# The last gate product and the member products of a graph layer's routing, moved to a turning bank

### Which function is being tuned?

```python
scores = xf @ gate_w + gate_b
scores = scores.at[:, :K_SHARED].set(NEG_INF)      # K_SHARED = 1
probs = jax.nn.softmax(scores, axis=-1)
topv, topi = jax.lax.top_k(probs, K_ROUTE)         # K_ROUTE = 3
combine = combine.at[jnp.arange(T)[:, None], topi].add(topv)
combine = combine.at[:, :K_SHARED].add(1.0)
h = jnp.einsum('td,edh->eth', xf, fc1_w) + fc1_b[:, None, :]
h = jax.nn.gelu(h, approximate=False)
h = (h - mu) * jax.lax.rsqrt(var + LN_EPS) * ln_w[:, None, :] + ln_b[:, None, :]
y = jnp.einsum('eth,ehd->etd', h, fc2_w) + fc2_b[:, None, :]
out = jnp.einsum('te,etd->td', combine, y)
```

### What was edited?

The last tile's gate scores and the two member products no longer use the output banks 6 and 7 but bank 5, the third turning bank; the two member products share it, in columns of their own. Before them TensorE waits until ScalarE has read the turned hidden rows out of that bank (`v_scaled`). The member products move into the first product of block 2, ahead of its fifth slice of six; TensorE waits for the readers of bank 5 only ahead of the next turning of hidden rows. On VectorE the membership moves ahead of block 2's subtraction (`hidden_low(2)`), and the slots ahead of block 2's normalisation.

```diff
--- before.py
+++ after.py
@@ -387,9 +387,8 @@
         two("x2", 3, (6, 7))
         two("gnn", 4, (6, 7))
         two("x2", 4, (6, 7))
-        groups([("gate", 1)], [7])
-        groups([("cnt", 0)], [6])
-        groups([("pos", 0)], [7])
+        groups([("gate", 1)], [5])
+        groups([("places", 0)], [5])
 
         full = [sem(f"full{b}") for b in range(8)]
         free = [sem(f"free{b}") for b in range(8)]
@@ -1278,12 +1277,10 @@
 
             def take_places():
 
-                ps = read(dve, ("cnt", 0))
-                emptied(dve.tensor_copy(total[:, :, :], ps[:, 0:NT * E].rearrange("p (i e) -> p i e", e=E)), ("cnt", 0))
-                ps = read(dve, ("pos", 0))
-                emptied(dve.tensor_copy(pos[:, :, :], ps[0:TP, 0:NT * E].rearrange("p (i e) -> p i e", e=E)), ("pos", 0))
-                taken(dve, ("cnt", 0))
-                taken(dve, ("pos", 0))
+                ps = read(dve, ("places", 0))
+                dve.tensor_copy(total[:, :, :], ps[:, 0:NT * E].rearrange("p (i e) -> p i e", e=E))
+                emptied(dve.tensor_copy(pos[:, :, :], ps[0:TP, NT * E:2 * NT * E].rearrange("p (i e) -> p i e", e=E)), ("places", 0))
+                taken(dve, ("places", 0))
                 for i in range(1, NT):
                     link(dve.tensor_tensor(total[:, i, :], total[:, i, :], total[:, i - 1, :], ALU.add))
                 link(dve.tensor_tensor(pos[:, 1:NT, :], pos[:, 1:NT, :], total[0:TP, 0:NT - 1, :], ALU.add))
@@ -1349,13 +1346,13 @@
             x_low(2)
             split_lo(dve, True, 0, range(5, C))
             probabilities()
+            members()
 
             hidden_low(2)
-            members()
             take_places()
+            slots()
             normalise(2)
             x_low(3)
-            slots()
 
             hidden_low(3)
             normalise(3)
@@ -1983,13 +1980,12 @@
             def places():
 
                 pe.wait_ge(member_ok, 1)
-                pe.wait_ge(y_ok, 2)
-                ps = fill(pe, ("cnt", 0))
-                filled(pe.matmul(ps[:, 0:NT * E], onesb[:, :], member[:, :, :].rearrange("p i e -> p (i e)"),
-                                 start=True, stop=True), ("cnt", 0))
-                ps = fill(pe, ("pos", 0))
-                filled(pe.matmul(ps[0:TP, 0:NT * E], prefix[:, 0:TP], member[:, :, :].rearrange("p i e -> p (i e)"),
-                                 start=True, stop=True), ("pos", 0))
+                pe.wait_ge(v_scaled, 2)
+                ps = fill(pe, ("places", 0))
+                pe.matmul(ps[:, 0:NT * E], onesb[:, :], member[:, :, :].rearrange("p i e -> p (i e)"),
+                          start=True, stop=True)
+                filled(pe.matmul(ps[0:TP, NT * E:2 * NT * E], prefix[:, 0:TP], member[:, :, :].rearrange("p i e -> p (i e)"),
+                                 start=True, stop=True), ("places", 0))
 
             for s in range(2):
                 taken(pe, ("gnn", 2, s))
@@ -2016,15 +2012,18 @@
                     out_bias().then_inc(biased, 1)
                 fc2(j, e_before)
 
+            def last_gate():
+
+                pe.wait_ge(v_scaled, 1)
+                gate(4)
+
             taken(pe, ("gate", 0))
-            turn_and_enter(1, 0, {3: lambda: turn_xn2(4), 5: lambda: gate(4)})
+            turn_and_enter(1, 0, {3: lambda: turn_xn2(4), 5: last_gate})
+            leave(1, 0)
             taken(pe, ("gate", 1))
-            leave(1, 0)
-            turn_and_enter(2, 0)
-            places()
-            taken(pe, ("cnt", 0))
-            taken(pe, ("pos", 0))
+            turn_and_enter(2, 0, {4: places})
             leave(2, 0)
+            taken(pe, ("places", 0))
             turn_and_enter(3, 0)
             leave(3, 0)
             pe.wait_ge(btab_ok, 1)
```

### What does the profiler show before the change?

How to read it: one execution, slowest core, us unless ns; L and a number is a source line. 1 busy time by engine, 2 the same in 40 slices (tenths; PEclk the granted TensorE clock), 3 DMA queues, 4 the chain that set the end, 5 groups by cost and what they waited for, 6 DMA issues and landing times.

```text
span 1185.8 us, 20975 instructions
## 1 busy us (share of the span) xinstructions
PE 1137.8 (96%) x6492; PEld 1008.3 (85%) x6493; DVE 755.9 (64%) x1154; ACT 657.0 (55%) x1040; POOL 500.4 (42%) x392
## 2 busy tenths in 40 slices
PE   6999999999989999999999999999999999999985
PEld 5999998788565778889999998888899989998874
DVE  7951644464687475425965975747775896666973
ACT  3222674264400163346786685857877868387953
POOL 1388888788702000442543531313443452123621
PEclk9999999999999999999999999999999999999988
DMA  9030005421200230156596575565786968378933
GB/s 307 27 92 2 3 2 127 126 84 25 75 1 24 97 120 14 27 169 206 207 347 240 201 267 176 185 217 200 286 297 224 351 208 320 102 258 310 357 94 98
DMA packets 62960, 191.85 MB, mean 162 GB/s; under 512 B 13867, under 2 KB 15206, under 8 KB 62916
## 3 DMA queue, kind: packets, MB, share of 16 engines
q1 hardware_dynamic: 51188, 173.01, 39.8%
q0 software_dynamic: 11728, 18.27, 8.8%
HBM read 178.81 MB, written 15.16 MB: 164 GB/s over the span
## 4 chain that ended last, share of the span: by engine, by line
PE 59%; POOL 19%; DVE 8%; issue 7%; DMA 3%; ACT 2%; ACTq 1%; DVEq 1%; SPq 0%; POOLq 0%
PE banks L1976 25%; PE banks L1956 23%; POOL edge_dram L737 18%; PE banks L1878 3%; PE banks L1926 3%; PE banks L1919 2%; PE banks L1856 1%; PE banks L1933 1%; DMA w2raw<-in_L_ffn_fc_w 1%; DVE oh L981 1%; PE banks L1840 1%; DVE w1lo L535 1%; DVE w2lo L535 1%; DVE erun L918 1%; ACT hid L1544 1%
## 5 line engine op out<-in xcount | busy, mean ns | idle before, releaser
L737 POOL DMA_INDIRECT edge_dram<-epair,eslot x165 | 220.3, 1335 | 92.6 <-issue 92.6
L814 POOL DMA_INDIRECT out<-ysb,sidx x27 | 119.6, 4431 | 203.6 <-issue 197.0
L522 ACT ACTIVATE w2hi<-w2raw 128x1536 fp32r<-128x1536 f32 x96 | 139.2, 1483 | 90.4 <-DMA w2raw<-in_L_ffn_fc_w 80.5
L535 DVE TENSOR_TENSOR w2lo<-w2raw,w2hi 128x1536 fp32r<-128x1536 f32 x96 | 164.3, 1753 | 21.2 <-ACT w2hi L522 18.4
L1976 PE MATMUL banks<-w2hi,hthi 128*128 128x384 f32 x624 | 162.6, 341 | 0.9 <-DVE htlo L1230 0.9
L1976 PE MATMUL banks<-w2lo,hthi 128*128 128x384 f32 x624 | 160.3, 338 | 0.0
L1976 PE MATMUL banks<-w2hi,htlo 128*128 128x384 f32 x624 | 159.8, 337 | 0.0
L522 ACT ACTIVATE w1hi<-w1raw 128x1536 fp32r<-128x1536 f32 x96 | 137.5, 1497 | 27.9 <-DMA w1raw<-in_L_ffn_fc_w 25.2
L535 DVE TENSOR_TENSOR w1lo<-w1raw,w1hi 128x1536 fp32r<-128x1536 f32 x80 | 141.4, 1830 | 0.0
L1956 PE MATMUL banks<-w1hi,xthi 128*128 128x512 f32 x486 | 139.5, 395 | 1.7 <-POOL w1lo L535 1.7
L1956 PE MATMUL banks<-w1lo,xthi 128*128 128x512 f32 x486 | 136.6, 389 | 0.0
(11 more groups left out here) (345 smaller groups left out, 1856.3 us busy)
## 6 DMA issues: line engine op xcount, KB each, us to landing
w1raw<-in_L_ffn_fc_w SPq DMA_DIRECT2D x96, 768.0 KB, 6.4
w2raw<-in_L_ffn_fc_w SPq DMA_DIRECT2D x96, 768.0 KB, 6.3
xs<-in_x SPq DMA_DIRECT2D x10, 336.0 KB
edge_dram<-epair,eslot POOLq DMA_INDIRECT x165, 2.6
wg<-in_L_gnn_W SPq DMA_DIRECT2D x1, 2304.0 KB, 12.9
wv<-in_L_mix_W_qkv SPq DMA_DIRECT2D x1, 2304.0 KB, 13.7
wk<-in_L_mix_W_qkv SPq DMA_DIRECT2D x1, 2304.0 KB, 17.6
wq<-in_L_mix_W_qkv SPq DMA_DIRECT2D x1, 2304.0 KB, 9.1
```

The costliest lines, as they stand in the source:

```text
L522: act.activation(unit(w2hi if second else w1hi, second, u), unit(w2raw if second else w1raw, second, u), ACT.Copy).then_inc(w2_hi if secon ...
L535: eng.tensor_tensor(unit(w2lo if second else w1lo, second, u), unit(w2raw if second else w1raw, second, u), unit(w2hi if second else w1hi, ...
L737: pool.indirect_dma_start(out=edge_dram, out_offset=bass.IndirectOffsetOnAxis(ap=eslot[:, k:k + 1], axis=0), in_=epair[:, k, :].bitcast(I3 ...
L814: pool.indirect_dma_start(out=out, out_offset=bass.IndirectOffsetOnAxis(ap=sidx[:, 0:1], axis=0), in_=ysb[:, :], in_offset=None, bounds_ch ...
```

### How long did it take before?

| what | value |
|---|---|
| time, median of 3 runs | 1186.57 us (1184.13 to 1187.35) |
| the profiled execution, its span | 1185.8 us |
| TensorE busy | 1137.8 us, 96% of the span |
| VectorE busy | 755.9 us, 64% |
| ScalarE busy | 657.0 us, 55% |
| GpSimd busy | 500.4 us, 42% |
| share of the chain that ended last, `fc2` products (L1976) | 25% |
| the same, `fc1` products (L1956) | 23% |
| mean granted TensorE clock | 0.985 of full |
| `fc2` of block 1, a piece of the chain | 14.27 us |

### What was expected?

TensorE's chain of products bounds the kernel from the first expert block on; 2.4 us standing + 3.5 tails - 0.2 handing over = 5.7 us, so 1186.6 - 5.7 = 1180.9 us, 8 times in 10 between 1178.6 and 1184.2.

### Faster or slower?

The kernel needs nearly the same time, 0.45% less.

The changed kernel took 1181.97 us (median of 6 runs, 1178.68 to 1184.18) beside 1186.88 us before (6 runs): a ratio of 0.9955, 95% interval 0.9938 to 0.9973, or about 5 us (3.2 to 7.4) less. On another chip, later, it took 1179.30 us (4 runs) beside 1185.12 us (7 runs), a ratio of 0.9941 (0.9923 to 0.9959).

A forecast was written before the change was run, and what follows sets the result against it.

The forecast's parts named there:

- About 2.4 us of standing go: TensorE's waits: 1.58 us after block 1's first product, 0.38 and 0.47 us around the member products, all to vanish.
- Each stop has a slow tail, and two tails of 1.76 us come back, 3.5 us in all: Second products of blocks 1 and 2, 14.27 and 14.25 us behind stops, should each get 1.76 us shorter.
- Without a tail the product takes 12.49 us, as in block 4: Second product behind a stop: block 4's 12.49 us was the yardstick, against 14.25 us (14.27 in block 1).
- The tail comes from the stop: Early in the second product the clock is 0.54; without a stop, full. If it falls anyway, about 2.4 us remain.
- The handing over costs 0.2 us: A cost of 0.2 us for handing over, subtracted from the gain in the sum.
- The slot work ahead of block 2's normalisation fits by 2 us: On VectorE, slots end near 474, normalisation and low part near 480; TensorE needs them near 482.4. Too late: 1188 us.
- Nothing later in the chain stands for anything but TensorE's own work: Later in the chain TensorE waits only for its own work, so the 5.7 us gain should reach the end.

### Why was the prediction right in its time, and where its terms were off?

The forecast was 5.7 us less, at 1180.9 us; 4.9 us less were measured by the medians (interval 3.2 to 7.4 us by the ratio), at 1181.97 us, and 5.8 us less on another chip. The main cause is that TensorE, which bounds the kernel from the first expert block on, no longer stands 1.58 us for the reader of the gate scores and 0.38 and 0.47 us around the member products, and no longer runs at half clock for a while after the longer stop. That lengthened the second expert product (`fc2`, 72 matmuls) of block 1 by about 1.4 to 2.6 us in the three profiles with the stop. From block 1's turning of hidden rows to block 4's it took 92.88 us before and 86.73 after in the first profiles, 93.06 and 86.66 in the second ones.

That the sum came within about 1 us is in part luck: the clock probably gave less than its term, 0.56 us came from a place that was not in the sum, and behind block 4 the changed kernel takes 27.44 us a block where the one before takes 27.41, about 0.75 us over 21 blocks that the sum did not have either.

- *About 2.4 us of standing go.* Right. These idle times are gone from the changed kernel's timeline. The 0.38 us were the wait for the output bank, as the prediction says, though the trace names no releaser: ScalarE's reading of it ended at 472.07, TensorE began at 472.17, and that reading had waited for the membership work, which the change also moves ahead. With the gate product alone moved the kernel was 3.1 us faster (ratio 0.9974, interval 0.9956 to 0.9992), with everything else moved and the gate product left 3.2 us (0.9973, 0.9953 to 0.9994).
- *Each stop has a slow tail, and two tails of 1.76 us come back, 3.5 us in all.* This term was mis-sized. The stop of 1.6 us had a tail in all three profiles that hold it, but of different length: block 1's product took 14.27, 15.46 and 15.37 us, against 12.8 to 12.9 without the stop. The stop around the member products had one in one profile of three: 14.25, 12.69 and 12.71 us with the same idle times to 0.01 us. The prediction took one execution's tails for those of every execution. By the mean clock of 39 executions before and 10 after, the clock gives back about 2.4 us, with a standard error of 0.9; this figure alone does not exclude 3.5.
- *Without a tail the product takes 12.49 us, as in block 4.* Not quite. The yardstick was the wrong block: in the kernel before, block 3's product, which follows no stop, takes 12.71 us, and so does block 2's in the changed kernel. Block 1's takes 12.94, of which some 0.13 us go to waiting for the last low part of its weights, which VectorE ends at 451.52 where TensorE would go on at 451.44.
- *The tail comes from the stop.* Right, for the stop of 1.6 us. With transposes in place of the idle time, and nothing else changed, block 1's product took 12.7 us at a clock of 1.00, in one profile. The span times the share of the clock that was not granted was 13.2 us on average over 10 executions, beside 16.3 over 31 of the kernel before on the same chip. The kernel was 1.8 us faster than before, though its interval (3.8 us faster to 0.2 slower) just touches no change. For the shorter stop nothing is shown, as it had a tail in one profile of three even without transposes.
- *The handing over costs 0.2 us.* No such cost shows. Block 2's first product took 12.47 us with the member products in it, against 12.27 without, but these 0.2 us are the member products themselves, which took 0.25 us behind it before. Where no tail followed, block 2's turning of hidden rows to block 3's took 29.20 us with the old order and 28.27 with the new, 0.93 us less, and 0.86 of that is the idle time.
- *The slot work ahead of block 2's normalisation fits by 2 us.* Right: it ended at 473.0 where 474 was estimated, the low part of the next tokens at 479.15 where 480 was, and TensorE came at 482.0. With the slot work put back behind the normalisation the kernel took 1179.30 us, a ratio of 0.9957 to before, where the changed kernel has 0.9955 and 0.9941: no loss or gain from its place that could be seen.
- *Nothing later in the chain stands for anything but TensorE's own work.* Not quite. 0.56 us of standing ahead of block 4, where the loop begins, went as well. It is there in all four profiles with the member products behind block 2's first product (0.56 to 0.76 us) and in none of the four where they are inside it. The trace names no releaser, and the cause stays open. In the last two blocks TensorE waits 5.6 to 8.0 us in every profile, on VectorE, GpSimd and ScalarE by turns, and how much differs from one execution to the next: 7.1 and 6.6 us before, 6.7 and 8.0 after.

### What carries over to other kernels?

A short result that borrows a bank of the main work makes the main work wait for the reader; put it into a bank whose next user comes a whole product later, and move the wait there. Price a stop of TensorE by its idle time, which came again to 0.05 us in each of three profiles, and take the slow clock behind it as a range from several profiles, not as a figure from one. Compare a disturbed product with an undisturbed one of a neighbouring block, since the same product differs between blocks by 0.2 us.

### What did the runs show of the hardware?

After the stop of 1.6 us ahead of block 1's second product the granted clock (a share of full speed) fell not in the stop but behind it, when TensorE was at work again. In the first profile of the kernel before TensorE stood from 440.5 to 442.1; in stretches of 1 us the clock was 1.00 up to 443 and 0.50, the 1.2 GHz level, from 444 to 447. Three of these stretches (length, busy PE, PEld, DVE, ACT, POOL, clock, DMA share, GB/s):

```profile
441.00:442.00 1.00, 0.00 (x0) 0.00 (x0) 1.00 (x2) 1.00 (x3) 0.00 (x0) 1.00 0.00 0
...
443.00:444.00 1.00, 1.00 (x4) 0.75 (x5) 1.00 (x1) 1.00 (x2) 0.50 (x1) 0.85 0.00 0
444.00:445.00 1.00, 1.00 (x5) 1.00 (x5) 1.00 (x3) 0.98 (x4) 0.03 (x1) 0.50 0.43 96
```

In the second profile it was 0.50 from 442 to 448, behind a stop that ended at 441.0. So one and the same stop cost block 1's product about 1.5 us in one execution and 2.5 us in another, against the 12.8 to 12.9 us without it. A stop in two parts of 0.39 and 0.47 us was followed by half clock in one execution and by none in two. The Trainium skill, page "TensorE: Matmul & The Clock Gate", section "What's actually happening", has one and the same kernel begin with a different number of slow matmuls from run to run, depending on the phase of the clock gate when it starts. In the middle of this kernel the traces show a like variation behind a stop, the 1.5 and 2.5 us just given.

With transposes by the identity in the stop, 12 of them in 1.5 us, the clock stayed at 1.00, and the product behind them took 12.68 us. The Trainium skill, the same page, section "Part 4: PE-mode transpose", says that the full clock does not engage in transpose mode; the one profile with them shows that they held a clock that was already full, and no run here shows whether they would raise a low one.
